# Moving the second unit's four sum-of-squares additions from GpSimd to VectorE

**Profiler page.** The page is one execution under the profiler, slowest core; times in us unless marked ns, Lnnn a source line. Parts: engine busy times, 40 slices in busy tenths (PEclk is TensorE's granted clock), DMA queues, the critical chain, the costliest instruction groups (busy, mean ns, idle before and its releaser), DMA issues. The chain is left out here.

```text
span 2102.8 us, 30966 instructions
## 1 busy us (share of the span) xinstructions
PE 1959.5 (93%) x10944; PEld 1552.6 (74%) x10944; DVE 1535.2 (73%) x1739; ACT 1128.5 (54%) x1456; POOL 616.8 (29%) x404
## 2 busy tenths in 40 slices
PE   6899999999999999999999999999998999878997
PEld 5677777777777777777777777777776777656886
DVE  7667787679767876887679758885878587975236
ACT  4445565556555655566456545754665467532223
POOL 2423252225222521252135213530343044310001
PEclk9999999999999999999999999999999999988999
DMA  3454332333233222422333233323322332331122
GB/s 97 134 166 134 124 115 62 101 133 104 72 94 136 89 82 93 142 90 79 93 115 108 87 100 106 103 94 102 111 97 92 106 116 82 101 100 36 51 65 91
DMA packets 101735, 210.59 MB, mean 100 GB/s; under 512 B 14512, under 2 KB 40752, under 8 KB 101616
## 3 DMA queue, kind: packets, MB, share of 16 engines
q1 hardware_dynamic: 99104, 204.32, 30.6%
q0 software_dynamic: 2512, 4.46, 0.7%
HBM read 191.70 MB, written 17.04 MB: 99 GB/s over the span
## 5 line engine op out<-in xcount | busy, mean ns | idle before, releaser
L58 PE MATMUL psum<-xT_hi,w_hi 128*128 128x512 f32 x1336 | 543.3, 407 | 23.7 <-DVE w_lo L988 9.2
L59 PE MATMUL psum<-xT_lo,w_hi 128*128 128x512 f32 x1336 | 523.6, 392 | 0.0
L60 PE MATMUL psum<-xT_hi,w_lo 128*128 128x512 f32 x1336 | 523.3, 392 | 0.0
L1296 POOL TENSOR_TENSOR hsc<-hb,cpar 128x1024 f32<-128x1024 f32 x64 | 137.3, 2146 | 714.9 <-ACT hb L1081 714.9
L1184 DVE SCALAR_TENSOR_TENSOR hb<-psum,cpar,hb 128x1023 f32<-128x1023 f32 x189 | 242.2, 1282 | 140.3 <-ACT hb L1062 135.8
L58 PEld LDWEIGHTS psum<-xT_hi,w_hi 128*128 128x128 f32 x1336 | 251.9, 189 | 105.5 <-issue 36.9
L60 PEld LDWEIGHTS psum<-xT_hi,w_lo 128*128 128x128 f32 x1336 | 251.7, 188 | 55.3
L59 PEld LDWEIGHTS psum<-xT_lo,w_hi 128*128 128x128 f32 x1336 | 252.3, 189 | 47.1
L66 PE MATMUL psum<-w_hi,g_hi 128*128 128x512 f32 x512 | 212.0, 414 | 34.1 <-DVE g_lo L1233 33.9
L1155 DVE TENSOR_TENSOR m_t<-m_t,bcg 128x1024 f32<-128x1024 f32 x128 | 206.0, 1609 | 15.8 <-ACT m_t L1016 15.3
L1011 ACT ACTIVATE psum<-psum 128x1024 f32<-128x1024 f32 x128 | 129.5, 1012 | 163.8 <-PE psum L1346 163.8
(11 more groups left out here) (142 smaller groups left out, 3251.6 us busy)
## 6 DMA issues: line engine op xcount, KB each, us to landing
bcg<-bcg_scratch SPq DMA_DIRECT2D x128, 768.0 KB, 4.4
w_raw<-w_main SPq DMA_DIRECT2D x256, 256.0 KB, 2.6
w_raw<-w_ffn SPq DMA_DIRECT2D x22, 256.0 KB, 2.6
w_raw<-w_down SPq DMA_DIRECT2D x22, 256.0 KB, 2.6
w_raw<-w_bcdt SPq DMA_DIRECT2D x17, 256.0 KB, 3.1
bcg_scratch<-hb SPq DMA_DIRECT2D x8, 512.0 KB, 3.2
bcg_scratch<-pb_st SPq DMA_DIRECT2D x8, 512.0 KB, 3.4
bcg_scratch<-pg_st SPq DMA_DIRECT2D x8, 512.0 KB, 4.6
```

The source lines that it names most:

```text
L58: pe.matmul(out, w_hi[:, w], x_hi[:, kc, cols], start=(kc == 0), stop=False)
L59: pe.matmul(out, w_hi[:, w], x_lo[:, kc, cols], start=False, stop=False)
L60: last = pe.matmul(out, w_lo[:, w], x_hi[:, kc, cols], start=False, stop=(kc == KC - 1))
L1296: pool.tensor_tensor(hsc[:, 4 * q + i, :], hb[i % 2][:, :], cpar[:, 4 * q + i, TAPS + 1:TAPS + 2].to_broadcast([P, L]), ALU.mult).then_inc ...
```

**Old kernel.**

| | before |
|---|---|
| median of three runs | 2099.38 us (2091.67 to 2102.12) |
| span of the profiled execution | 2102.8 us |
| TensorE matmuls busy | 1959.5 us (93%), 10944 matmuls |
| VectorE busy | 1535.2 us (73%) |
| ScalarE busy | 1128.5 us (54%) |
| GpSimd busy | 616.8 us (29%) |
| GpSimd additions into `sq_acc` (L1287) | 56, 147.9 us, mean 2642 ns |
| VectorE `g_lo` (L1233) | 128, 104.8 us, median 684 ns, mean 819 ns, longest 2841 ns |
| VectorE `w_lo` of a block (L992) | 128, 119.0 us, mean 930 ns; 0.74 us at 1828.87 us |
| VectorE gate products (L1164) | 64, 94.7 us, mean 1489 ns |
| twelve matmuls of the out-projection at full clock | 2.80 us (an L68 record starts at 1842.19 us, the one twelve later at 1844.99 us) |

**Computes.**

```python
y = (Y_diag + Y_off).reshape(b, L, H, P) + D_res
scan_out = y.reshape(b, L, INTER)
xg = scan_out * jax.nn.silu(gate)
xr = xg.reshape(b, L, G, INTER // G)
xr = xr * jax.lax.rsqrt(jnp.mean(xr * xr, axis=-1, keepdims=True) + EPS)
normed = xr.reshape(b, L, INTER) * norm_weight
return normed @ out_proj_w.T
```

**Change tried.** The four additions of unit q = 1 leave GpSimd's order and enter VectorE's, one at the end of the work for each of blocks 2 to 5, after the low parts for the next block and, in block 2, after the last gate product. The waits are the same.

```diff
+                def add_squares(J, i):
+
+                    dve.wait_ge(s_sq, tile4(J, 1, i) + 1)
+                    dve.wait_ge(s_sa, summed(J, 1, i) - 1)
+                    dve.tensor_tensor(sq_acc[:, :], sq_acc[:, :], gate[:, i, :], ALU.add).then_inc(s_sa, 1)
+
...
                         if 0 <= k + 1 < UP:
                             gate_y(J, 1, k + 1)
+                        if 2 <= k < 2 + UP:
+                            add_squares(J, k - 2)
...
-                def add_squares(J, q, i):
-                    pool.wait_ge(s_sq, tile4(J, q, i) + 1)
-                    wait(pool, s_sa, summed(J, q, i) - 1)
+                def add_squares(J, i):
+                    pool.wait_ge(s_sq, tile4(J, 0, i) + 1)
+                    wait(pool, s_sa, summed(J, 0, i) - 1)
                     pool.tensor_tensor(sq_acc[:, :], sq_acc[:, :], gate[:, i, :], ALU.add).then_inc(s_sa, 1)
...
                 def norm_group(J):
                     unit(J, 0)
                     unit(J, 1)
-                    for i in range(UP):
-                        add_squares(J, 1, i)
-
```

More of the change, by code:

```diff
@@ L1291, in unit @@
                         if q and i == 3:
-                            add_squares(J, 0, 1)
+                            add_squares(J, 1)
                         pool.wait_ge(s_silu, tile4(J, q, i) + 1)
@@ L1303, in unit @@
                         if q and c < 2:
-                            add_squares(J, 0, c + 2)
+                            add_squares(J, c + 2)
                         if c:
```

**Estimate beforehand.** The prediction took TensorE, busy for 93% of the span and waiting for VectorE in the out-projection, to set the end. 2099.4 us less 49 plus 3 gave 2053 us; it said 2055 us, between 2040 and 2078.

**After the run.** New time over old: 0.9783, so faster.

The kernel after takes 2052.51 us, median of four runs (2051.94 to 2052.78), against 2099.57 us before (four runs, one more than the table of before had, 2091.67 to 2102.12): a ratio of 0.9783, 95% interval 0.9766 to 0.9800, or 47.1 us less. The profiled execution spans 2050.8 us where before spanned 2102.8 us.

What follows compares the result with a forecast made beforehand.

Steps and rivals of the forecast that it cites:

- the main cause: Out-projection, before block 3: GpSimd's three back-to-back additions (8.67 us) hold VectorE and seem to cause TensorE's 3.64 us stall.
- The sum: Whole kernel: 2099.4 us less 49 us recovered plus 3 us charged gives 2053 us, given as 2055 us.
- the loss: Out-projection, block 2 to block 6: 17.34 us against 11.20 us, so 6.1 us a group, 49 us in eight.
- The charge for the additions on VectorE: Mainly block 2, with a gate product on top: 0.3 to 0.5 us a group, 3 us in all.
- VectorE's need: Out-projection blocks: low parts and an addition take about 2.6 us of VectorE, just within TensorE's 2.80 us.
- The step that was wrong: Behind the long wait before block 3: clock at 0.66 for five microseconds, so the stall costs more than its length.
- The feared other side: Out-projection: VectorE slow for another reason, additions wholly on TensorE's path, 39 us, near 2138 us; slower by over 0.5%: 0.03.

**Why the prediction was right: the main cause, and the one step that was not.**

The main cause is that GpSimd's additions held VectorE's instructions, and TensorE waited for VectorE. With the additions moved the kernel takes 2052.5 us against 2099.6 us. In the last norm group three VectorE instructions took 9.12 us beside three GpSimd additions, and 2.64 us once the additions had left GpSimd. With the additions moved and four GpSimd additions put back on a tile of their own it takes 2098.4 us again, so it is GpSimd being at work there, and not the order or the semaphores of the sum, that cost the 47 us. No run tells whether GpSimd's reads or its writes hold VectorE.

The sum, point by point. A block is twelve matmuls of the out-projection. The prediction read the loss as the distance between the starts of blocks 2 and 6, 17.34 us, less 11.20 us for four blocks at full rate: 6.1 us a group. Measured after the change, the distance is 11.64 us: 5.7 us a group were recovered, and 5.8 us over the seven blocks ahead of TensorE's sums of the squares, 46.6 us in eight groups. The charge for the additions on VectorE, 0.3 to 0.5 us a group, held: 0.44 us remain over 11.20 us, and leaving the additions out altogether shortened the stretch by 0.34 us a group, at block 4, behind the one block where VectorE has a gate product and an addition. VectorE's need, two low parts and an addition at 2.6 us a block against TensorE's 2.80 us, showed in the trace too (such rounds start 2.40 us apart): the additions of blocks 3 to 5 cost TensorE nothing. So 2053 us by the sum, 2055 us as given, and 2052.5 us measured.

The step that was wrong: "Behind the long wait the granted clock falls to 0.66 of full for five microseconds, so the stall costs more than its own length." The 0.66 is the mean of a window in which the clock was at its 1.2 GHz level for 3.4 us. The stall, a wait of 3.64 us before block 3, did cost more than its length, but not through the clock. With four filler matmuls put into that wait in the kernel before, TensorE's clock stayed at its 2.4 GHz level, and the seven blocks of a group became only 0.4 us shorter (26.1 in place of 26.5 us), the whole kernel no faster (2099.9 against 2097.7 us). With fourteen short fillers the seven blocks took the same 26.1 us, and the kernel 2114.7 us, with longer stops of TensorE elsewhere. Block 3 ran faster and then waited 1.54 us, because VectorE's low parts for block 4 were late as well, behind a gate product of 3.40 us; block 6 was late once more behind the fourth GpSimd addition. From block 3 to block 4 the kernel before took 4.59 us and from block 5 to block 6 3.15 us, against 2.80 us each: that is the 2.1 us beyond the long wait. The sum escaped the error because it was taken from the starts of blocks and not from the recorded wait with a price for the clock on top.

The feared other side, that the additions would lie wholly on TensorE's path and bring 2138 us, needed VectorE to be slow for another reason than GpSimd. It was not: without GpSimd beside them the same VectorE instructions took 0.68 to 1.22 us in place of 2.83 to 3.40 us.

**What to carry to other kernels.**

Work given to GpSimd need not be free for VectorE: compare the longest record of a VectorE instruction with its median (here 2.90 against 0.75 us for `w_lo`), and look at what GpSimd does at that moment. Where VectorE is the engine that others wait for, an addition of 1.22 us done by itself can be cheaper than a GpSimd addition that holds it for 2.2 us, as each of the three back-to-back ones did. Size a stall by the distance between two points of the engine that sets the end, not by the wait that the profile names: here the long wait was 3.64 us and the loss 6.1 us a group, since later operands were late too.

**What the runs showed of the hardware.**

- VectorE instructions with an operand in PSUM show no such holding. In the scan, where GpSimd works beside VectorE too, the groups of the kernel after by line and shape (busy us, mean ns) have `y_off` from PSUM near the 0.68 us of an undisturbed instruction, and `xdt`, of the same width from two SBUF tiles, half as long again. None of the 112 `y_off` records took over 0.70 us, though 24 of them run beside a GpSimd instruction; `xdt` took 0.68 us alone and 1.28 us on average in the 70 records that run beside one, 2.88 us at the most:

```profile
L1147 DVE TENSOR_TENSOR xdt<-rows_sb,dts 128x512 f32<-128x512 f32 x128 | 129.0, 1008 | 36.8 <-ACT rows_sb L1004 36.8
...
L1205 DVE TENSOR_TENSOR y_off<-psum,edec 128x512 f32<-128x512 f32 x112 | 76.3, 682 | 13.5 <-PE psum L1412 13.5
```

- A VectorE instruction that starts ahead of the GpSimd instruction beside it was not held: the gate product at 1830.13 us in before took 1.22 us, though the first GpSimd addition starts at 1830.49 us. It is so in the whole trace of before: 91 VectorE records with two SBUF inputs (low parts, gate products and the scan's `m_t`, `xdt` and sums into `hsc`) were running when a GpSimd tensor operation began, and none took over 0.02 us more than alone; the 197 that began during one took 0.05 to 2.2 us more.

- After an idle stretch of 3.6 us, TensorE's clock fell about 1 us into the next block. Matmuls started 0.43 us apart instead of 0.23 us, the 1.2 GHz level, for about 3.4 us in each of the eight groups of before; after the change this happened in these blocks of none of them.
- A longer loop body may cost time at the loop's turn: 14 more TensorE instructions in the body went with 12 us more of stops for which the profile names no cause. This was seen, not isolated.
